# The attention terms of the second graph layer move into the general branch, and a bound from weight norms picks the branch

**Profiler page.** One profiled execution on the slowest core, in us unless ns is written; L12 is line 12 of the kernel. 1 busy time (PEld: TensorE's weight loads), 2 busy tenths in 40 slices (PEclk: granted clock), 3 DMA queues, 4 the chain that ended last, 5 costly groups with the idle time before them and its releaser, 6 DMA issues.

```text
span 1725.3 us, 25036 instructions
## 1 busy us (share of the span) xinstructions
PE 1632.9 (95%) x7817; PEld 741.9 (43%) x7817; DVE 1189.5 (69%) x2509; ACT 425.0 (25%) x942; POOL 182.2 (11%) x197
## 2 busy tenths in 40 slices
PE   6899999999999999999999999999999999999932
PEld 3334444444444444444444444444444444444410
DVE  4988597766777777777777777777777777777422
ACT  2233322222222222222222222222222222222200
POOL 1333300000000000000000000000000000000161
PEclk9999999999999999999999999999999999999966
DMA  6455445555555555555555555555555555553569
GB/s 231 104 134 165 128 136 132 121 117 122 122 125 126 121 124 120 122 123 127 122 122 127 128 128 128 128 128 128 128 122 123 123 126 127 120 122 81 141 181 191
DMA packets 412032, 225.11 MB, mean 130 GB/s; under 512 B 345696, under 2 KB 345696, under 8 KB 411872
## 3 DMA queue, kind: packets, MB, share of 16 engines
q1 hardware_dynamic: 405216, 207.96, 50.4%
q0 software_dynamic: 6784, 16.78, 4.4%
HBM read 107.22 MB, written 33.56 MB: 82 GB/s over the span
## 4 chain that ended last, share of the span: by engine, by line
PE 85%; DVE 7%; issue 3%; POOL 2%; DMA 1%; ACT 0%; SPq 0%; POOLq 0%; DVEq 0%; ACTq 0%
PE bank L1005 84%; POOL ht L522 1%; DVE rows L697 1%; DVE h1t L709 1%; DVE ht L994 1%; DVE stats L686 1%; DVE rows L702 1%; DMA h1t<-h1s 1%; DVE ci L869 0%; DVE cm L866 0%; DVE rows L871 0%; POOL rstd L480 0%; PE bank L1018 0%; DVE wijf L759 0%; PE bank L1155 0%
## 5 line engine op out<-in xcount | busy, mean ns | idle before, releaser
L1005 PE MATMUL bank<-v,work 128*128 128x512 f16 x3072 | 693.9, 379 | 4.6 <-DMA work<-gmat 3.7
L1005 PE MATMUL bank<-ht,tb 128*128 128x512 f16 x3072 | 693.3, 379 | 0.0
L1005 PEld LDWEIGHTS bank<-v,work 128*128 128x128 f16 x3072 | 300.1, 98 | 367.6 <-DMA work<-gmat 5.9
L1005 PEld LDWEIGHTS bank<-ht,tb 128*128 128x128 f16 x3072 | 298.1, 98 | 355.6
L871 DVE SCALAR_TENSOR_TENSOR rows<-bank,r_all,rows 128x512 f32<-128x512 f32 x256 | 189.1, 739 | 205.7 <-PE bank L1005 205.7
L608 ACT ACTIVATE rows<-rows,shift 128x512 f32<-128x512 f32 x256 | 181.5, 709 | 415.7 <-DVE shift L879 415.7
L874 DVE TENSOR_REDUCE bmax<-rows 128x1 f32<-128x512 f32 x256 | 175.6, 686 | 8.9
L827 DVE SCALAR_TENSOR_TENSOR gmat<-rows,gmat 128x512 f16<-128x512 f32 x256 | 175.6, 686 | 5.8 <-ACT gmat L624 5.8
L866 DVE MAX8 cm<-rows 128x8 f32<-128x512 f32 x256 | 175.9, 687 | 0.2 <-DVE r_all L822 0.2
L869 DVE FIND_INDEX8 ci<-cm,rows 128x8 uint32<-128x512 f32 x256 | 175.2, 684 | 0.0
L624 ACT ACTIVATE gmat<-rows 128x512 f16<-128x512 f32 x256 | 154.8, 616 | 12.2 <-DMA work<-gmat 9.1
(11 more groups left out here) (96 smaller groups left out, 695.7 us busy)
## 6 DMA issues: line engine op xcount, KB each, us to landing
rows<-in_adj_dram SPq DMA_DIRECT2D x256, 256.0 KB, 3.1
rows<-in_x_dram SPq DMA_DIRECT2D x8, 1024.0 KB, 6.1
tt_scratch<-rows SPq DMA_DIRECT2D x8, 1024.0 KB, 5.0
tb<-tt_scratch SPq DMA_DIRECT2D x32, 256.0 KB, 2.7
xt<-in_x_dram SPq DMA_DIRECT2D x32, 256.0 KB, 3.0
out_dram<-x SPq DMA_DIRECT2D x32, 256.0 KB, 3.3
out_dram<-ht POOLq DMA_DIRECT2D x8, 1024.0 KB, 19.5
wh_scratch<-whs SPq DMA_DIRECT2D x31, 256.0 KB, 3.3
```

The lines of the kernel that those rows point to most:

```text
L1005: ins = nc.tensor.matmul(dst, a, b, start=first and n == 0 and m == 0, stop=last and n == len(cs) - 1 and m == 2)
```

**Timings so far.**

| what | before |
|---|---|
| time, median of 3 runs | 1730.07 us |
| time of the profiled execution's span | 1725.3 us |
| busy in the span: PE, DVE, ACT, POOL | 1632.9, 1189.5, 425.0, 182.2 us |
| PE busy between 20 and 40, 40 and 60, 60 and 80 us | 17.93, 18.26, 16.24 us |
| PE busy between 80 and 100, 100 and 120, 120 and 140 us | 17.27, 18.92, 20.00 us |
| PE busy between 200 and 1600 us | 1397.25 of 1400 us, granted clock 1.00 |
| POOL L494 and L499 (`w1` times `lin`) | 4.51 us each |
| DVE L759 (sums to `wijf`, 8 of them) | 4.9 us together |
| DVE L871, one block of 512 of a row tile | 739 ns |
| one-hot branch chosen; the flag is written at | 1667.78 us |

**Reference program.**

```python
h = relu(layernorm(x))
q, k, v = h @ Wq + bq, h @ Wk + bk, h @ Wv + bv
x = x + softmax(q @ k.T / sqrt(512) + adj + adj) @ v

h = relu(layernorm(x))
wh = (h @ weight).reshape(4096, 8, 64)
awh_i = (wh * linear_i).sum(axis=2)
awh_j = (wh * linear_j).sum(axis=2)
e = leaky_relu(awh_i[:, None, :] + awh_j[None, :, :], 0.2)
e = e + ((1.0 - adj) * -1e10)[:, :, None]
x = x + einsum('ijh,jhf->ihf', softmax(e, axis=1), wh)
```

**Modification.** The folding of `lin` into `w1`, the matmuls with `wij`, their eviction and the maxima over `aij` go. ScalarE squares and sums `lin_i`, `lin_j` and `w1` once, ahead of `group(1, 1)`; the flag is formed from these norms. The general branch computes `aij` from `wh` itself.

```diff
-            pool.wait_ge(w_in[3], 16)
-            pool.wait_ge(lin_in, 16 * 2)
-            nc.gpsimd.tensor_tensor(w1lin[0], wraw[:, 3], linb[:, 0]..., ALU.mult).then_inc(w1lin_ok, 1)
             rsqrt(Q, x_stats, 2, rstd_ok)
             rsqrt(Q, x_stats, 3, rstd_ok)
-            pool.wait_ge(u_ok, 1)
-            nc.gpsimd.tensor_tensor(w1lin[1], wraw[:, 3], linb[:, 1]..., ALU.mult).then_inc(w1lin_ok, 1)
...
             group(0, 0)
+            act.wait_ge(w1_lo, 1)
+            act.wait_ge(lin_in, 16 * 2)
+            for n in range(2):
+                nc.scalar.activation(linb[:, n], linb[:, n], ACT.Square, accum_out=red[:, 2 + n:3 + n])
+            w1_row = wraw[:, 3].rearrange("p c n -> p (c n)")
+            nc.scalar.activation(w1_row, w1_row, ACT.Square, accum_out=red[:, 1:2]).then_inc(bound_ok, 1)
             group(1, 1)
-            act.wait_ge(wij_ok, 1)
...
             split_low(3, w1p, w1_lo)
-            fold_lin(0)
             group(1, 1, 2)
-            fold_lin(1)
-            settle()
-            link(nc.vector.tensor_scalar(wij[:, 0], wijf[:, :, :], W_UP, None, op0=ALU.mult))
-            settle()
-            nc.vector.scalar_tensor_tensor(wij[:, 1], ...).then_inc(wij_ok, 1)
...
-                    if tl is not None and g == (5 if tq is not None else NB - 1):
-                        dve.wait_ge(wh_mm, tl.t + 1)
-                        nc.vector.tensor_scalar(aij[:, ds(tl.t, 1), :]..., aij_ps[:, 0:2 * H], ...).then_inc(aij_ok, 1)
...
-            dve.wait_ge(aij_ok, NT)
             settle()
-            nc.vector.tensor_reduce(red[:, 0:1], gap_all[:, :], AX.X, ALU.min, negate=True)
-            nc.vector.tensor_reduce(red[:, 1:2], aij[:, :, 0:H], AX.XY, ALU.max, apply_absolute_value=True)
-            nc.vector.tensor_reduce(red[:, 2:3], aij[:, :, H:2 * H], AX.XY, ALU.max, apply_absolute_value=True)
-            nc.vector.memset(red[:, 3:4], 0.0).then_inc(red_ok, 1)
+            dve.wait_ge(bound_ok, 1)
+            nc.vector.tensor_reduce(red[:, 0:1], gap_all[:, :], AX.X, ALU.min, negate=True).then_inc(red_ok, 1)
...
-            link(nc.vector.tensor_scalar(flagf[:, 0:1], flagf[:, 0:1], 4.0, 200.0, op0=ALU.mult, op1=ALU.add))
+            link(nc.vector.tensor_scalar(flagf[:, 0:1], flagf[:, 0:1], 2.0 * NORM * KAPPA, 200.0,
+                                         op0=ALU.mult, op1=ALU.add))
+            settle()
+            link(nc.vector.scalar_tensor_tensor(flagf[:, 0:1], redall[:, 1:2], 4.0 * NORM * P / KAPPA, flagf[:, 0:1],
+                                                ALU.mult, ALU.add))
...
                     if tl is not None and g == 4:
                         pe.wait_ge(h1t_in, 16 * (tl.t + 1))
-                        pe.wait_ge(aij_ok, tl.t)
                         pe.wait_ge(wh_ok, tl.t)
                         split_mm(wh_ps[:, :], lambda c: ((h1t[:, 0, c], h1t[:, 1, c]), (w1p[:, 0, c], w1p[:, 1, c])),
-                                 range(C))
-                        split_mm(aij_ps[:, 0:2 * H],
-                                 lambda c: ((h1t[:, 0, c], h1t[:, 1, c]), (wij[:, 0, c], wij[:, 1, c])),
                                  range(C)).then_inc(wh_mm, 1)
```

More of the change, by code:

```diff
@@ L41 @@
 LATE_UP = 16.0
+NORM = float(D) ** 0.5
+KAPPA = 10.0
 P_UP = 32768.0
@@ L100, in build @@
         w1p = sb("w1p", [P, 2, C, D], f16)
-        wij = sb("wij", [P, 2, C, 2 * H], f16)
         xt = sb("xt", [P, 2, D], f32)
@@ L135, in build @@
         c_half = sb("c_half", [P, 1], f32)
-        wijf = sb("wijf", [P, C, 2 * H], f32)
         red = sb("red", [P, 4], f32)
@@ L147, in build @@
         linb = xt[:, :, :]
-        w1lin = [vraw[:, 7 * C * D:8 * C * D].rearrange("p (c n) -> p c n", c=C), wraw[:, 1]]
         wvp = work[:, :].rearrange("p (a c n) -> p a c n", a=2, c=C)
@@ L168, in build @@
         bank = [ctx.enter_context(nc.psum_tensor(f"bank{i}", [P, BW], f32)) for i in range(8)]
-        qk_ps, av_ps, wh_ps, aij_ps = bank[0:4], bank[4], bank[6], bank[7]
+        qk_ps, av_ps, wh_ps = bank[0:4], bank[4], bank[6]
         wt_ps, g_ps, fold_ps, v_ps, t_ps = bank[2:8], bank[2:6], bank[6], bank[0:4], bank[4:8]
@@ L190, in build @@
         b_rows_in, bkcol_in, lin_in, bv_in = sem("b_rows_in"), sem("bkcol_in"), sem("lin_in"), sem("bv_in")
-        w1lin_ok, wij_ok = sem("w1lin_ok"), sem("wij_ok")
+        bound_ok = sem("bound_ok")
         ident_ok, consts_ok, ident_0, u_ok = sem("ident_ok"), sem("consts_ok"), sem("ident_0"), sem("u_ok")
@@ L210, in build @@
         x1_stats, rstd1_ok, h1_ok = sem("x1_stats"), sem("rstd1_ok"), sem("h1_ok")
-        h1_hi, h1_lo, h1t_in, wh_mm, wh_ok, wh_out, aij_ok = (
-            sem("h1_hi"), sem("h1_lo"), sem("h1t_in"), sem("wh_mm"), sem("wh_ok"), sem("wh_out"), sem("aij_ok"))
+        h1_hi, h1_lo, h1t_in, wh_mm, wh_ok, wh_out = (
+            sem("h1_hi"), sem("h1_lo"), sem("h1t_in"), sem("wh_mm"), sem("wh_ok"), sem("wh_out"))
         dve_step, pool_step = sem("dve_step"), sem("pool_step")
@@ L224, in build @@
         gen_wh_in, gen_adj_in, gen_x1_in = sem("gen_wh_in"), sem("gen_adj_in"), sem("gen_x1_in")
+        gen_lin_in, gen_prod = sem("gen_lin_in"), sem("gen_prod")
         gen_aj_in = [sem("gen_aj0_in"), sem("gen_aj1_in")]
@@ L330, in _ @@
                     sp.wait_ge(xg_used, NT)
-                    sp.wait_ge(wij_ok, 1)
+                    sp.wait_ge(bound_ok, 1)
                     load_row(0)
@@ L428, in _ @@
                 sp.wait_ge(one_hot_ok, 1)
+                sp.wait_ge(av_done, NB * NT)
+                sp.dma_start(wh_all, wh_rows.rearrange("t p n -> p t n")).then_inc(gen_wh_in, 16)
+                for n, lin in enumerate((lin_i, lin_j)):
+                    sp.dma_start(linb[:, n], lin.rearrange("a h f -> (a h f)").partition_broadcast(P))\
+                        .then_inc(gen_lin_in, 16)
                 for b in range(C):
@@ L436, in _ @@
                 sp.wait_ge(ajt_out, 16 * NT)
-                sp.wait_ge(av_done, NB * NT)
-                sp.dma_start(wh_all, wh_rows.rearrange("t p n -> p t n")).then_inc(gen_wh_in, 16)
                 sp.wait_ge(p_lo, NB * NT)
@@ L490, in _ @@
             rsqrt(Q, x_stats, 1, rstd_ok)
-            pool.wait_ge(w_in[3], 16)
-            pool.wait_ge(lin_in, 16 * 2)
-            nc.gpsimd.tensor_tensor(w1lin[0], wraw[:, 3], linb[:, 0].unsqueeze(1).broadcast_to([P, C, D]),
-                                    ALU.mult).then_inc(w1lin_ok, 1)
             rsqrt(Q, x_stats, 2, rstd_ok)
             rsqrt(Q, x_stats, 3, rstd_ok)
-            pool.wait_ge(u_ok, 1)
-            nc.gpsimd.tensor_tensor(w1lin[1], wraw[:, 3], linb[:, 1].unsqueeze(1).broadcast_to([P, C, D]),
-                                    ALU.mult).then_inc(w1lin_ok, 1)
             t_low(0)
@@ L753, in split_low @@
                                                ALU.mult, ALU.subtract).then_inc(done, 1)
[L755 to L761, removed]
             dve.wait_ge(bkcol_in, 16)
@@ L805, in _ @@
             split_low(3, w1p, w1_lo)
-            fold_lin(0)
             group(1, 1, 2)
-            fold_lin(1)
-            settle()
-            link(nc.vector.tensor_scalar(wij[:, 0], wijf[:, :, :], W_UP, None, op0=ALU.mult))
-            settle()
-            nc.vector.scalar_tensor_tensor(wij[:, 1], wijf[:, :, :], W_UP, wij[:, 0], ALU.mult, ALU.subtract)\
-                .then_inc(wij_ok, 1)
             with dve.Fori(1, NG // 2 - 1) as k:
@@ L888, in step @@
                                                        ALU.max, ALU.subtract).then_inc(h1_lo, 1)
-                    if tl is not None and g == (5 if tq is not None else NB - 1):
-                        dve.wait_ge(wh_mm, tl.t + 1)
-                        nc.vector.tensor_scalar(aij[:, ds(tl.t, 1), :].rearrange("p a n -> p (a n)"),
-                                                aij_ps[:, 0:2 * H], 1.0 / W_UP, None, op0=ALU.mult).then_inc(aij_ok, 1)
                 if tq is not None:
@@ L936, in _ @@
             dve.wait_ge(redall_ok, 1)
-            link(nc.vector.tensor_tensor(flagf[:, 0:1], redall[:, 1:2], redall[:, 2:3], ALU.add))
+            link(nc.vector.tensor_tensor(flagf[:, 0:1], redall[:, 2:3], redall[:, 3:4], ALU.add))
             settle()
-            link(nc.vector.tensor_scalar(flagf[:, 0:1], flagf[:, 0:1], 4.0, 200.0, op0=ALU.mult, op1=ALU.add))
+            link(nc.vector.tensor_scalar(flagf[:, 0:1], flagf[:, 0:1], 2.0 * NORM * KAPPA, 200.0,
[3 more added lines that the diff above has]
+                                                ALU.mult, ALU.add))
             settle()
@@ L947, in _ @@
                     dve.wait_ge(gath_in[g], 16 * Q)
+                dve.wait_ge(gen_wh_in, 16)
+                dve.wait_ge(gen_lin_in, 16 * 2)
+                prod = Count(gen_prod)
+                with dve.Fori(0, NT) as t:
+                    prod.enter(t, 4)
+                    for n in range(2):
+                        prod.inc(nc.vector.tensor_tensor(bvb[:, :], wh_all[:, ds(t, 1), :].rearrange("p a n -> p (a n)"),
```

(10 more changed lines are left out.)

**Predicted.** TensorE was taken to end both stretches of the path, waiting for VectorE in the first stage and nearly full from 200 to 1600 us. Sum: 1730.1 - 9.3 - 9.5 + 0.2 = 1711.5 us, range 1706 to 1717 us.

**Effect.** The edit saved 1.4% of the run time.

The kernel after the change takes 1705.16 us (median of 4 runs, 1704.75 to 1705.89) against 1729.84 us before: 24.7 us less, ratio 0.9861, 95% interval 0.9850 to 0.9873. The medians leave out two executions that stood far off: one of 1778.93 us, at a mean granted clock of 0.933, of the kernel with the whole fold put back, and one of 5572.97 us of the kernel before, in the last comparison; neither left a trace.

A forecast was written before the change was run, and what follows sets the result against it.

The forecast's parts named there:

- The loop: Per-tile steps: the 12 wij matmuls hold TensorE 0.30 us a step; 31 tiles ahead of the closing gathers give 9.3 us.
- The first stage, cause: Before the scores: GpSimd's two products hold VectorE up about 4.2 us each; the sums add 4.9 us of VectorE work.
- The first stage, size: TensorE's waits for VectorE before the scores all go: 9 us plus about half a microsecond, 9.5 us in the sum.
- ScalarE's squares: First stage: three squares, about 3.3 us, beside VectorE's statistics delay v at most one microsecond, absorbed by the lead.
- Transfers and the end: Kernel's end: GpSimd gathers hold it, so no gain; one more VectorE step for the flag adds 0.2 us.
- The base: Whole kernel: the starting time of 1730.1 us, from which the gains read in the trace were subtracted.
- the rival in which the weaker bound sends the kernel into the general branch: At the flag: bound near 10,000 exceeds the smallest gap, general branch runs, about 5,900 us; chance 3 in 100.

**Why the prediction had the two main causes and fell short in its sum.**

The main cause of the 24.7 us is twofold. TensorE no longer waits for VectorE in the first stage, which gives 11.8 us, and it no longer runs 12 matmuls of 16 columns per tile, which gives 9.4 us (31 tiles of 0.303 us). Each was changed alone: the old kernel without these matmuls gained 9.8 us, and the new kernel with GpSimd's products and VectorE's sums put back lost 14.1 us.

- **The loop.** The prediction priced the small matmuls at 0.30 us a tile from the distance between neighbours, not at their busy time of 0.45 us, and at 9.3 us in all. That was right: each step shrank from 44.33 to 44.03 us, and with these matmuls and their eviction alone removed the old kernel took 1718.94 instead of 1728.74 us, with steps of 44.03 us.
- **The first stage, cause.** The prediction said that VectorE is held up while GpSimd multiplies `w1` by `lin`, and that the sums of the products load it further. Both were shown. With only the two products put back into the new kernel, and no instruction reading them, the time rose by 8.3 us to 1713.42 us, and a VectorE instruction of 0.55 us took 4.72 us again. With only the sums put back it rose by 4.0 us to 1709.20 us. The Trainium skill's page "SBUF — State Buffer", section "Who interferes with whom", has VectorE and GpSimd share a pair of ports that one of them holds for a whole instruction, and counts `tensor_scalar` among VectorE's instructions that can be shut out. The trace agrees: the call of 4.73 us, from 61.86 to 66.59 us, lay beside GpSimd's product of 4.51 us, from 61.80 to 66.31 us.
- **The first stage, size: this step failed.** The prediction took "9 us, plus about half a microsecond more", and the stage gave 11.8 us. It listed four waits where the trace has seven; the three left out (0.67, 0.26 and 0.82 us) make 1.75 us, and the half microsecond covered a third of that. The 7.6 us that the busy times show idle between 60 and 120 us had these three in them; with the two waits ahead of 60 us (3.1 us) they make 10.7 us. And each wait is 0.16 us longer than its bracket, since a matmul's row lasts 379 ns and the next can follow after 216 ns: 1.1 us for seven waits. Together 2.3 us short. This alone would have left the time inside the range: 11.8 us lies between the 4 and 15 us that the range allowed for the stage, and the sum would have been 1709.2 us.
- **ScalarE's squares.** The prediction had them delay `v` by at most a microsecond and called that covered by VectorE's lead. VectorE waited 0.87 us for them and TensorE did not wait, so this held, but with 0.3 us to spare. With VectorE's sums put back, 5.3 us of work, 3.4 us came back as waits of TensorE.
- **Transfers and the end: this step failed too.** The prediction said that the end gains nothing, took off 0.2 us for a longer flag, and named no transfer. The flag's added VectorE step did take 0.2 us. But two waits for the transposed `h1` shrank, in the third tile by 0.77 us and in the last but one by 1.18 us, and small shifts of the other sign followed. Net of the loop's own 0.30 us steps they gave 1.2 us where the sum had -0.2 us. Both profiles of the old kernel have the third tile's wait (0.61 and 0.59 us), and the last two transfer waits make 3.03 and 3.41 us together; the six profiles without the small matmuls, one of them of the old kernel with these alone removed, have no wait there and 2.03 to 2.12 us at the end. So this gain belongs to the loop's part of the change; what shortens the waits is not shown.
- **The base: the third step that failed.** The prediction subtracted what it read in one trace from the median time. The execution behind that trace spans 1725.3 us, while 22 later ones have a median of 1727.7 us. What the longer ones have more of is not in the trace that was read. A second profile of the old kernel shows part: TensorE at a granted clock of half, 1.2 instead of 2.4 GHz, in a spell of 3.4 us near 68 us, after its longest wait, and again near 246 us. The first was absorbed by the wait behind it, the second cost 1.7 us. Five of the eight profiles have a wait of 3.74 to 3.76 us: two of the old kernel, and one each with the loop's matmuls removed, with the whole fold put back and with the products put back. Three of these five have the spells; none of the three without that wait has them (two of the new kernel, one with the sums put back). This is suggestive and no more. The rest of the spread stays open; between the two profiled executions of the old kernel, 0.9 us was an earlier start and 0.4 us longer transfer waits.

The parts: forecast 18.6 us, 2.3 us from the first stage, 0.1 us in the loop, 1.4 us from the transfers and the end, 2.3 us from the base: 24.7 us. The range was drawn from the first stage alone and allowed nothing for the last two, 3.7 us; that is what put the time below it.

The chosen branch was the one with the gathers, as before: the rival in which the weaker bound sends the kernel into the general branch, at about 5,900 us, did not come to pass. (Its own terms, 256 pairs at 16.8 us, make 4,300 us more, or 6,000 us.) Which branch the one execution of 5572.97 us of the old kernel took is not known.

**What to carry to other kernels.**

Where an engine on the path waits in short pieces, add up its idle time over the whole stretch (here 60 minus 52.4 us of busy time between 60 and 120 us) instead of a list of the largest waits, and lengthen each TensorE wait by the difference between a matmul's row and its pace. Price small matmuls by the distance to the next neighbour: 0.30 us, where the rows said 0.45 us. A GpSimd instruction that nobody waits for can still hold the path through VectorE. And before a gain is taken from a trace, compare its span with those of other executions: here the trace was of a short one, and the gain read from it came out 2.3 us too small against the medians.

**What the runs showed of the hardware.**

- A VectorE `tensor_scalar` of 128 x 512 float32 took 0.55 us alone and 4.72 or 4.73 us when it came beside a GpSimd `tensor_tensor` of 4.51 us, in all five profiles with such a product. Four calls in a row that began beside another such product took 6.11 instead of 1.92 us.
- Twelve matmuls of 16 columns, each with its own weight load, took 0.30 us from start to start, 25 ns each.
- TensorE's granted clock fell to half for 3.4 us in three executions, after a wait of 3.75 us, and once more 174 us after it had risen, behind a wait of 2.1 us that all eight profiles have; two executions with a first wait of 3.74 and 3.76 us had no fall. A fall followed by a wait for another engine cost nothing; one in a busy stretch cost 1.7 us.
